# A masked Gram reduction whose loads move from SyncE's queue to GpSimd's software queue

### Which function is being tuned?

```python
# x: (2048, 40, 128) float32, w: (40, 40) float32
mask = jnp.triu(jnp.ones((F, F)), k=1)
gram = jnp.einsum('bfd,bgd->bfg', x, x)
logit = jnp.einsum('bfg,fg->b', gram, w * mask)
return logit[:, None]                      # (2048, 1)
```

### What does the change do?

GpSimd issues one transfer of 1 MB a group in place of SyncE's two of 512 KB, with the same rows and lanes and with one semaphore a slot. It issues the first ahead of its own set-up work (fills and masks), five more behind it, and each later one behind the halving of the group that held the slot. TensorE waits for a whole group. SyncE loads `x_end` after six groups have been multiplied; before, it did so behind all groups.

```diff
-        x_loaded = [[sem(f"x_loaded_{s}_{k}") for k in range(STEPS)] for s in range(RING)]
+        x_loaded = [sem(f"x_loaded_{s}") for s in range(RING)]
 # SyncE
-            def load(slot, turn, odd):
...
-                for k in range(STEPS):
-                    sp.dma_start(x_ring[:, slot, k * STEP:(k + 1) * STEP, :],
-                                 by_lane[0:ALL_LANES, k * STEP:(k + 1) * STEP, :])\
-                      .then_inc(x_loaded[slot][k], 16)
-            for g in range(GROUPS):
-                if g >= RING:
-                    sp.wait_ge(multiplied, (g - RING + 1) * STEPS)
-                load(g % RING, g // 2, g % 2)
+            sp.wait_ge(multiplied, RING * STEPS)
             for i, (a, b) in enumerate(ENDS):      # x_end
 # GpSimd
+            def load(g):
+                first_row = (g // 2 * TURN + g % 2) * LANES
+                rows = x_rows[first_row:first_row + TURN * LANES, :]
+                pool.dma_start(x_ring[:, g % RING, :, :],
+                               rows.rearrange("(g p) d -> p g d", p=2 * LANES)[0:ALL_LANES, :, :])\
+                    .then_inc(x_loaded[g % RING], 16)
+
+            load(0)
             pool.memset(mask[:, :], 1.0).then_inc(mask_filled, 1)
...
+            for g in range(1, RING):
+                load(g)
...
-            for g in range(FIRST):
+            for g in range(GROUPS):
                 pool.wait_ge(multiplied, (g + 1) * STEPS)
                 halve(products[:, g % PRODS, ON_ACT:G, :]).then_inc(halved, 1)
-            with pool.Fori(0, ROUNDS) as r:
...
+                if g + RING < GROUPS:
+                    load(g + RING)
 # TensorE
             def group(g):
+                pe.wait_ge(x_loaded[g % RING], 16 * (g // RING + 1))
                 for a, b in HEADS:
                     step = g * STEPS + a // STEP
-                    if a % STEP == 0:
-                        pe.wait_ge(x_loaded[g % RING][a // STEP], 16 * (g // RING + 1))
```

More of the change, by code:

```diff
@@ L114, in _ @@
         def _(sp):
-            def load(slot, turn, odd):
-                first_row = (turn * TURN + odd) * LANES
-                rows = x_rows[first_row:first_row + TURN * LANES, :]
-                by_lane = rows.rearrange("(g p) d -> p g d", p=2 * LANES)
-                for k in range(STEPS):
-                    sp.dma_start(x_ring[:, slot, k * STEP:(k + 1) * STEP, :],
-                                 by_lane[0:ALL_LANES, k * STEP:(k + 1) * STEP, :])\
-                      .then_inc(x_loaded[slot][k], 16)
-            for g in range(GROUPS):
-                if g >= RING:
-                    sp.wait_ge(multiplied, (g - RING + 1) * STEPS)
-                load(g % RING, g // 2, g % 2)
+            sp.wait_ge(multiplied, RING * STEPS)
             for i, (a, b) in enumerate(ENDS):
```

### Where does the old version spend its time?

The page is one execution under the profiler, slowest core; times in us unless marked ns, Lnnn a source line. Parts: engine busy times, 40 slices in busy tenths (PEclk is TensorE's granted clock), DMA queues, the critical chain, the costliest instruction groups (busy, mean ns, idle before and its releaser), DMA issues.

```text
span 167.6 us, 2555 instructions
## 1 busy us (share of the span) xinstructions
PE 157.5 (94%) x376; PEld 62.7 (37%) x376; DVE 127.9 (76%) x136; ACT 118.4 (71%) x767; POOL 50.1 (30%) x55
## 2 busy tenths in 40 slices
PE   7699999999799999999999999999999999999860
PEld 7444444434233343333333334433334333333320
DVE  0068788887678888778888778888878888877792
ACT  3066788867857876677777677788677878668662
POOL 3013223422222343222343222234322234322230
PEclk9999999999999999999999999999999999999997
DMA  4999999999999999999999999999999999999700
GB/s 132 290 290 290 290 291 290 290 290 291 292 272 296 289 292 288 291 288 292 288 290 290 292 286 286 288 291 290 290 290 290 288 290 290 292 291 286 139 0 2
DMA packets 89560, 44.81 MB, mean 267 GB/s; under 512 B 2257, under 2 KB 89553, under 8 KB 89553
## 3 DMA queue, kind: packets, MB, share of 16 engines
q1 hardware_dynamic: 89401, 44.71, 110.8%
q10 hardware_dynamic: 152, 0.02, 0.1%
HBM read 44.71 MB, written 0.01 MB: 267 GB/s over the span
## 4 chain that ended last, share of the span: by engine, by line
issue 59%; POOL 22%; PE 11%; DMA 3%; DVE 2%; POOLq 1%; ACTq 1%; DVEq 0%
POOL products L168 22%; PE y L189 10%; DMA w_lanes<-in_L_rec_W_dram 3%; DVE products L241 1%; POOLq L177 1%; DVE end_products L286 1%; ACTq L317 1%; DVE lane_sums L257 0%; DVE lane_sums L245 0%; POOLq L174 0%; PE end_totals L232 0%; DVE weights L263 0%; DVE end_logits L297 0%; DVE logits L292 0%; DVEq L262 0%
## 5 line engine op out<-in xcount | busy, mean ns | idle before, releaser
L189 PE MATMUL y<-x_ring,weights 120*120 120x512 f32 x336 | 150.6, 607 | 3.5 <-DMA x_ring<-in_r_x_dram 2.1
L304 ACT ACTIVATE products<-products 120x128 f32<-120x128 f32 x378 | 111.2, 295 | 42.4 <-DVE products L241 42.4
L241 DVE TENSOR_TENSOR products<-y,x_ring 120x1024 f32<-120x1024 f32 x84 | 102.9, 1225 | 30.3 <-PE y L189 29.1
L189 PEld LDWEIGHTS y<-x_ring,weights 120*120 120x120 f32 x336 | 55.9, 182 | 93.0 <-issue 46.4
L168 POOL TENSOR_TENSOR products<-products 120x448 f32<-120x448 f32 x42 | 47.7, 1136 | 111.9 <-DVE products L241 111.9
L304 ACT ACTIVATION_READ_ACCUMULATOR products<-products (+1 forms) x378 | 70.6, 187 | 0.0
L245 DVE TENSOR_REDUCE lane_sums<-products 120x448 f32 (+1 forms) x42 | 25.6, 609 | 0.1
L212 PE MATMUL y<-zeros 120*120 120x128 f32 x20 | 4.2, 397 | 1.1 <-DVE zeros L260 1.1
L212 PEld LDWEIGHTS y<-zeros 120*120 120x120 f32 x20 | 4.0, 298 | 1.1 <-DVE zeros L260 1.1
L263 DVE TENSOR_TENSOR weights<-w_lanes,mask 120x120 f32<-120x120 f32 x1 | 0.3, 284 | 5.3 <-DMA w_lanes<-in_L_rec_W_dram 5.3
L206 PEld LDWEIGHTS totals<-batch_ones,lane_sums 120*96 120x96 f32 x12 | 2.0, 163 | 3.1 <-issue 3.1
(11 more groups left out here) (14 smaller groups left out, 2.4 us busy)
## 6 DMA issues: line engine op xcount, KB each, us to landing
x_ring<-in_r_x_dram SPq DMA_DIRECT2D x84, 512.0 KB, 7.3
x_end<-in_r_x_dram SPq DMA_DIRECT2D x2, 240.0 KB, 6.5
x_end<-in_r_x_dram SPq DMA_DIRECT2D x1, 120.0 KB, 4.2
w_lanes<-in_L_rec_W_dram ACTq DMA_DIRECT2D x3, 6.2 KB
x_end<-in_r_x_dram SPq DMA_DIRECT2D x1, 40.0 KB, 4.9
out_dram<-logits SPq DMA_DIRECT2D x1, 6.8 KB
out_dram<-end_logits SPq DMA_DIRECT2D x1, 1.2 KB
out_dram<-end_logits ACTq DMA_DIRECT2D x1, 0.0 KB
```

Source lines behind the costliest of these rows:

```text
L189: return nc.tensor.matmul(into, weights[:, :], moving, start=True, stop=True)
L241: nc.vector.tensor_tensor(products[:, g % PRODS, a:b, :], y[:, (g * STEPS + k) % BUFS, :, :], x_ring[0:LANES, g % RING, a:b, :], ALU.mult) ...
L304: last = nc.scalar.activation(prods[:, j, :], prods[:, j, :], ACT.Copy, accum_out=lane_sums[:, bass.ds(first_sum + j * apart, 1)])
```

### How long did it take before?

| what | value |
|---|---|
| measured time, median of 3 runs | 169.37 us (169.28 to 169.83) |
| the profiled execution: time, span | 169.33 us, 167.6 us |
| granted TensorE clock, mean | 0.993 |
| PE, DVE, ACT, POOL busy | 94%, 76%, 71%, 30% |
| read from HBM | 44.71 MB |

### Did it help?

The kernel now needs 2.7% more time.

The changed kernel takes 174.13 us (median of 4 runs, 174.0 to 174.25); the kernel before took 169.6 us beside it. The ratio is 1.0267 (95% interval 1.0242 to 1.0292): slower by 4.5 us. Two slow executions of the experiments stand in their medians and not in their ratios: one of 238.44 us of seven in the last run, and one of 180.94 us of four in the run that loads from both queues, which is also the one profiled there.

What follows compares the result with a forecast made beforehand. Loads were taken to bound the kernel by a little, TensorE close behind. A faster queue would save about 3 us, the start cost 1 to 1.5, net some 2 us less: 167.4 us, range 164.5 to 195.

Steps and rivals of the forecast that it cites:

- What bounds the kernel: Whole kernel: loads bound it by a little, SyncE's queue keeping the 16 engines over 100% busy, TensorE close behind.
- TensorE's own pace: Steady groups: 3.49 us each without stalls, 42 x 3.49 = 146.5 plus about 3 for six chunk sums, 149.5.
- GpSimd has room to write the loads: GpSimd, each group: 3.5 us less 1.14 halving leaves 2.3 us to write 2048 rows' descriptors; taken to fit.
- The feared case: GpSimd, each group: descriptors take 3.5 us, a group about 4.6, the kernel about 210 us; slower in all 0.45.
- The software queue moves 512 B rows some per cent faster: Load stream: at least some per cent faster than 44.71 MB in about 154 us; TensorE then sets the pace.
- The case in which the rate stays: Kernel's end: old rate saves nothing; whole group (3.5 us) left, behind x_end bytes; some 4 us slower, near 173.
- the forecast with the faster queue: Whole kernel: TensorE sets the pace, saving about 3 us, less 1 to 1.5 at the start; 167.4 us.
- TensorE's wait for a first load of 1 MB: Kernel's start: first matmul needs all of a 1 MB transfer, not half, costing 1 to 1.5 us.

Runs made afterwards that it cites:

- the last run: Changed kernel with two 512 KB loads a group, a semaphore each, and x_end behind the last group, all on GpSimd's queue: 170.97 us, ratio 1.0072.

### Why was the prediction wrong?

**The main cause.** The kernel is bound by the stream of loads, at 290 GB/s between 10 and 150 us before and after the change; the software queue brought no rate, and the change moved three things for the worse around a stream of the same speed. Whole groups in place of halves leave TensorE eight passes and not four behind the last landing: with halves put back the changed kernel went from 174.13 to 172.47 us, 1.66. The bytes of x_end, loaded early, go ahead of the last group: with them put behind it, 172.96 us, 1.17. The stream starts later, since GpSimd issues its first load at 1.33 us and takes 1.29 to write it: 1.85 MB in the first 10 us where the kernel before has 2.24. Delaying the first load of the kernel before, so that it had 1.82 MB by then, cost 1.17 us. Halves and x_end last together, all still on the software queue, gave 170.97 us, 1.24 over the kernel before, about the cost of that late start; so little or nothing is left for the queue itself. The same large loads and the early x_end from SyncE's queue gave 173.46 us, a loss of 3.9 us without the software queue; about 1.2 of it (an estimate), though, is a fall of the stream behind the x_end loads that the changed kernel does not have.

**What bounds the kernel: right, with TensorE's own pace mis-sized.** The prediction said that the loads bound it by a little, with TensorE close behind. They do: holding back the kernel before's first load by 1.5 us cost 1.17 us although TensorE began no later. But TensorE's own limit lies further below the loads' than was forecast: from its first pass to x_end's, 152.6 us before, it was given 149.5 without waits. When longer rows let it run almost without waits, it took 145.4 us: 3.44 a group and not 3.49, and 0.12 for each of the six sums over a chunk of groups, where 3 us for all six had been allowed. A stream fast enough was worth some 7 us and not 3.

**GpSimd has room to write the loads: right.** The prediction allowed 2.3 us a load beside the halving; writing a load takes 1.17 us, so a group costs GpSimd 2.3 us of 3.6 in all, and even two smaller loads at 0.89 us each did not hold the end. The feared case, 3.5 us a load and 210 us in all, did not come.

**The software queue moves 512 B rows some per cent faster: wrong.** This is the step that failed, and the forecast of 167.4 us stood on it. No row had borne it out. The queue packs up to eight rows into a packet of 4 KB, an eighth of the packets, and still moves 290 GB/s. With sixteen rows of a lane taken from one stretch of 8 KB, other rows than the result needs, it moved 427 GB/s from 10 to 20 us and the kernel took 162.49 us. So the pieces as they lie in HBM hold the rate, not the queue, and packets of 4 KB in place of 512 B did not help; whether it is a piece's length or its place stays open. The Trainium skill, DMA: Bandwidth & Descriptors, section "Why small descriptors are slow (HBM only)", names two costs of a small piece, a few cycles a packet and the metadata of each operation, and says that packing spreads out the first alone. This trace agrees that packing is no cure: it shows no gain from it at 512 B.

**The case in which the rate stays, put near 173 us: close, partly by luck.** It had the whole group behind the last landing and x_end's bytes, together about 4 us; they measured 1.66 and 1.17 alone and 3.16 together. So the two terms together were put about 0.8 us too high, and that hid part of a term it left out, the later start of the stream, 1.2 us. The excess lies with x_end's bytes: 0.66 MB are 2.3 us at 290 GB/s (an estimate), and 1.17 came back; why not more is not shown. A later start was counted only in the forecast with the faster queue, as TensorE's wait for a first load of 1 MB; this wait is real (first matmul at 8.62 us, not 6.70) but costs nothing, since with halves TensorE started at 6.44 us and the last landing moved by 0.4 us only.

**The slow passes at the start: not foreseen, and free.** TensorE's first passes came 0.86 us apart in place of 0.43. A warm-up twice as long removed that and gained 0.19 us.

### What carries over to other kernels?

When the transfers are busy from end to end, a time is made of three numbers: when the stream starts, its rate, and what is left to do behind its last byte; read each before asking which queue issues the loads. A larger load bought nothing here, and at the end it cost what the consumer does with the part that could have come earlier (1.66 us), so keep the last pieces small and the bytes needed last at the back. A faster queue is to be shown by a row: 512 B pieces ran at 290 GB/s from either queue here, and only 8 KB stretches were faster. And what a faster stream can save is set by the next engine's pace without waits, here 145.4 us where 152.6 were taken.

### What did the runs show of the hardware?

Two queues that shared the engines got nearly equal numbers of packets, not of bytes. With SyncE loading the first six groups in 512 B packets and GpSimd the others in 4 KB packets, from 20 to 40 us the first queue moved 0.77 MB in 1,534 packets and the second 5.05 MB in 1,377; a load of 512 KB took 25.8 us to land. In the changed kernel the small x_end loads, beside GpSimd's, were slow as well: 240 KB took 17.4 us to land, where it took 6.5 in the kernel before. The Trainium skill, DMA: Bandwidth & Descriptors, section "SWDGE vs HWDGE vs iDMA", says that an engine goes round its queues and that the packet is the boundary at which it switches; the packet counts agree.

Writing a load costs GpSimd 1.17 us for 2,048 pieces, 0.89 for 1,024 and 0.57 for 128 of 8 KB: sixteen times the pieces took about twice the time.

TensorE's clock fell between the warm-up and the first group in some runs. With x_end behind the last group on GpSimd's queue, TensorE waited 3.52 us there, and the stretch from 8 to 14 us has a granted clock of 0.50, the 1.2 GHz level, with the passes 0.85 us apart; behind it they come 0.43 apart.

```profile
8.00:14.00 6.00, 5.34 (x7) 2.17 (x8) 1.22 (x1) 0.30 (x2) 1.97 (x2) 0.50 1.04 293
```

In the changed kernel, after a wait of 2.88 us, the same view prints 1.00 from 8 to 13 us, though its passes lie as far apart; there the pace of the weight loads tells more than the clock's column. The length of the wait alone does not part slow starts from quick ones: with the first load of the kernel before held back, a wait of 0.86 us was followed by passes 0.85 us apart, while in the kernel before 1.41 us was followed by 0.43.
